# Attention with a small FFN on one core: group 0 as a list of its own, maxima from high parts and 13 tiles ahead, loop written out

## The edit

The hardware loop is written out in Python, so all four batches have code of their own. The order of the first group is a new list: projections 2 (tiles 1 to 3) and 3, turns of groups 1 and 2, the low-rank weight products and the turn of xn of batch 1. The first maxima (all 16 of group 0 and the first three of group 1) are taken from the high parts of q and k alone. The other maxima run 13 tiles ahead of the scores instead of 16, VectorE reduces them as the first thing in a slot after the normalisation, and the rows of maxima are turned at slots 13 and 5 instead of 9 and 0. The two rows of maxima and the head turn that start group 0 use banks of `pv_ps`. FFN block f of batch 0 runs in group f + 1. GpSimd's first rotation waits until VectorE's is done.

```diff
-STEP_0 = {0: ("proj", 0), 1: ("proj", 1), 2: ("proj", 2), 3: ("turn_1", 0), 4: ("turn_1", 1), 5: ("maxrow", 1),
-          6: ("xn_turn", 1), 7: ("turn_1", 2), 8: ("ffn1", 0), 9: ("proj", 3), 10: ("maxrow", 0), 11: ("turn", 0),
-          12: ("turn", 1), 13: ("ffn_turn", 0), 14: ("turn", 2), 15: ("ffn2", 0)}
+SCRATCH = {1: ("ffn1", 0), 2: ("turn", 0), 3: ("turn", 1), 4: ("proj", 0), 5: ("maxrow", 1), 6: ("proj", 1),
+           7: ("proj", 2), 8: ("proj", 3), 9: ("ffn_turn", 0), 10: ("out_turn", 0), 11: ("out_turn", 1),
+           12: ("turn", 2), 13: ("maxrow", 0), 14: ("out", 0), 15: ("ffn2", 0)}
+MAX_AHEAD = 13
+GROUP_0 = {0: [("proj", 2, 1)], 1: [("proj", 2, 2)], 2: [("proj", 2, 3)], 3: [("proj", 3, 0)], 4: [("proj", 3, 1)],
+           5: [("proj", 3, 2)], 6: [("maxrow", 0, 1), ("turn", 1, 0)], 7: [("proj", 3, 3), ("turn", 1, 1)],
+           8: [("turn", 1, 2)], 9: [("xn_turn", 1)], 10: [("lora", 0)], 11: [("lora", 1)], 13: [("turn", 2, 0)],
+           14: [("turn", 2, 1), ("maxrow", 1, 0)], 15: [("turn", 2, 2)]}
+GROUP_0_MAX = {0: [(0, 6), (0, 7)], 2: [(0, 8), (0, 9)], 3: [(0, 10), (0, 11)], 4: [(0, 12), (0, 13)],
+               5: [(0, 14), (0, 15)], 8: [(1, 0), (1, 1)], 9: [(1, 2)], 10: [(1, 3)], 11: [(1, 4), (1, 5)],
+               12: [(1, 6), (1, 7)], 13: [(1, 8)], 14: [(1, 9), (1, 10)], 15: [(1, 11), (1, 12)]}
+def block_of(b, g):
+    f = g - 1 if b == 0 else g
+    return f if 0 <= f < FB else None
...
-            body("first", 0)
-            with eng.Fori(1, B - 1) as b:
-                body("mid", b)
-            body("last", B - 1)
+            for b in range(B):
+                for g in range(1 if b == 0 else 0, GROUPS):
+                    body(b, g)
...
+            def max_tile_hi(m, s, rounded):
+                head, rows = s // NT, slice((s % NT) * P, (s % NT + 1) * P)
+                pe.wait_ge(hi_ready, 6 * m + rounded)
+                wait(pe, max_done, m * SLOTS + s - 1)
+                nc.tensor.matmul(max_ps[s % 2][:], q_hi[m][0:64, head, rows], k_hi[m][0:64, :], start=True,
+                                 stop=True).then_inc(max_full, 1)
...
+            project(early["proj", 2, 0], 2, 0)
+            keep_busy(10, score_ps[0][:])
+            for j in (1, 0):
+                turn_heads(early["turn", 0, j], 0, 0, j)
+            for t in range(NT):
+                last = nc.tensor.transpose(pv_ps[1][:, t * P:(t + 1) * P], rotated[0][:, t, P:2 * P], ident[:])
+            last.then_inc(early_turn_full, 1)
+            keep_busy(2, score_ps[0][:])
+            for s in range(NT):
+                first_max_tile(s)
+            keep_busy(3, score_ps[0][:])
+            first_max_row(0)
+            first_max_tile(4)
+            first_max_tile(5)
+            keep_busy(6, score_ps[1][:])
...
+            pool.wait_ge(rotated_ready, 1)
+            rotate(1, last_two(1), 1, squares_done=True)
...
+                    ahead = n * SLOTS + s + MAX_AHEAD
+                    if ahead < B * GROUPS * SLOTS:
+                        max_tile(ahead // SLOTS, ahead % SLOTS)
```

More of the change, by code:

```diff
@@ L260, in attention_ffn @@
[L260 to L277, removed]
+        o_tok1 = o_tok[1][:].rearrange("p a b -> p (a b)")
+        q_int = o_tok1[:, 0:2 * FB * D].bitcast(I32)
+        deq_w = o_tok1[:, 0:2 * FB * D]
+        h01 = h_all[:, 0:2, :].rearrange("p a b -> p (a b)")
+        scale_rep = h01[:, 0:2 * FB * D]
@@ new lines, in attention_ffn @@
+        la = [y_tok[0:R, :, :], h01[0:R, 2 * FB * D:8 * D].rearrange("r (i d) -> r i d", d=D)]
+        lb = w_ffn[0:R, :, :]
+        EARLY = [("xn_turn", 0)] + [("proj", g, t) for g in range(2) for t in range(NT)]
+        EARLY += [("proj", 2, 0), ("turn", 0, 1), ("turn", 0, 0)]
+        EARLY += [use for s in range(SLOTS) for use in GROUP_0.get(s, [])]
+        early = {use: Use(n) for n, use in enumerate(EARLY)}
+        later = {}
+        for b in range(B):
+            for g in range(GROUPS):
+                for s in range(SLOTS):
+                    use = scratch_use(b, g, s) if b or g else None
+                    if use:
+                        later[b, g, s] = use + (Use(len(EARLY) + len(later)),)
@@ L279, in full, with use_at, scratch_at @@
+        epi = [Use(len(EARLY) + len(later) + n) for n in range(4)]
+        def use_at(b, g, s):
+            return later.get((b, g, s), (None, None, None))
+        def scratch_at(b, g, s):
+            return later[b, g, s][2]
         def full(eng, u):
@@ L355, in body @@
[L355 to L384, removed]
@@ L391, in _ @@
+            copy_hi(0, 0)
+            copy_hi(0, 1)
+            place_first(0, max_first[:])
+            place_first(1, max_row[0][0:NT, :])
             load_x(2)
             load_x(3)
-            batches(sp, body)
+            place_max(early["maxrow", 0, 1], 0, 1)
+            copy_hi(1, 0)
+            copy_hi(1, 1)
+            read(sp, early["lora", 1])
+            load(w_o, wo, w_o_in)
+            place_max(early["maxrow", 1, 0], 1, 0)
+            copy_hi(2, 0)
+            copy_hi(2, 1)
@@ new lines, in body @@
+            def body(b, g):
+                n = b * GROUPS + g
+                if g == 1 and b > 0:
+                    read(sp, scratch_at(b, 1, 0))
+                    sp.dma_start(out[b - 1].rearrange("(t p) d -> p t d", p=P), out_tok[:]).then_inc(out_stored, 16)
+                if n + 2 < B * GROUPS:
+                    copy_hi(n + 2, 0)
+                place_max(scratch_at(b, g, 5), g, 1)
+                if g == 3:
+                    if b == 0:
+                        read(sp, scratch_at(b, 3, 0))
+                    else:
+                        sp.wait_ge(out_stored, 16 * b)
+                    sp.dma_start(out_tok[:], x[b].rearrange("(t p) d -> p t d", p=P)).then_inc(x_again, 16)
+                if n + 2 < B * GROUPS:
+                    copy_hi(n + 2, 1)
+                if n + 1 < B * GROUPS:
+                    place_max(scratch_at(b, g, 13), (g + 1) % GROUPS, 0)
@@ L394, in _ @@
+            batches(body)
             read(sp, epi[3])
@@ L469, in next_xn, with last_two, body @@
                                         ALU.subtract).then_inc(ln_shifted, 1)
-            rotate(1, (pro["proj", 1, NT - 2], pro["proj", 1, NT - 1]), 1, squares_done=True)
+            def last_two(g):
+                return [early["proj", g, t] for t in (NT - 2, NT - 1)]
+            pool.wait_ge(rotated_ready, 1)
+            rotate(1, last_two(1), 1, squares_done=True)
             next_xn(1)
[L473 to L480, removed]
-                    if kind == "first" and 0 < g < B - 1:
-                        next_xn(g + 1)
-                    proj = (2, 9) if step_0 else (6, 7)
-                    if step_0 or use_at(kind, b, g, 7):
-                        rotate(n + 3, [use_at(kind, b, g, s)[2] for s in proj], (g + 3) % 2, squares_done=step_0)
-            batches(pool, body)
+            rotate(2, last_two(2), 0, squares_done=True)
+            rotate(3, last_two(3), 1, squares_done=True)
+            def body(b, g):
+                f = block_of(b, g)
+                if f is not None:
+                    ffn_power(b * FB + f)
+                if b == 0 and g < B - 1:
+                    next_xn(g + 1)
+                n = b * GROUPS + g
+                if n + 3 < B * GROUPS:
+                    rotate(n + 3, [scratch_at(b, g, s) for s in (7, 8)], (g + 3) % 2)
+            batches(body)
         @block.scalar
@@ L630, in _, with body @@
-            batches(act, body)
+            def body(b, g):
+                n = b * GROUPS + g
+                for s in range(SLOTS):
+                    exp(n, s)
+                    if b == 0 and g < B - 1 and s == 13:
+                        normalise_x(g + 1)
+                    if g == 0 and s == 0:
+                        copy_h0(b)
+                    if g == 1 and s == 0 and b < B - 1:
+                        if b == 0:
+                            read(act, early["xn_turn", 1])
+                        nc.scalar.activation(xn_hi[:], xn_t[:, (b + 1) * L:(b + 2) * L], ACT.Copy).then_inc(xn_hi_ready, 1)
+                    if b == 0 and g == 1 and s == 4:
+                        act.wait_ge(w_o_in, 16)
+                        nc.scalar.activation(w_o_hi[:], w_o, ACT.Copy).then_inc(w_o_hi_ready, 1)
+                    what, arg, u = use_at(b, g, s)
+                    if what == "proj":
+                        copy_raw(u, (g + 3) % GROUPS, arg)
+                    elif what == "turn":
+                        round_hi(u, (g + 2) % GROUPS, arg)
+                    elif what == "maxrow":
+                        copy_max(u, n if arg else n + 1, arg)
+                    elif what == "out_turn":
+                        round_o(u, arg)
+                    elif what == "ffn_turn":
+                        f = block_of(b, g)
+                        nc.scalar.activation(act_t, full(act, u)[:], ACT.Gelu, bias=bet[:, f:f + 1],
```

(135 more changed lines are left out.)

533 lines of the change are left out of this document (204 added, 329 removed).

## What the kernel has to compute

```python
q = (xn @ Wq.T).reshape(b, 512, 16, 64)           # 16 heads, 4 key/value heads
k, v = ((xn @ W.T).reshape(b, 512, 4, 64) for W in (Wk, Wv))
q, k = rope(rms_norm(q, q_norm_w)), rope(rms_norm(k, k_norm_w))
scores = einsum('bhqd,bhkd->bhqk', q, repeat(k, 4))         # no further scale
attn = softmax(scores) @ repeat(v, 4)
attn_out = attn.reshape(b, 512, 1024) @ Wo.T
h = xn
for blk in range(3):        # weights are 4-bit, dequantised, plus a rank-32 product
    y = gelu(layernorm(lin(h, 2 * blk)) )
    h = lin(y, 2 * blk + 1) + h
out = x + attn_out + h
```

## Where the time went without the edit

| | |
|---|---|
| timed runs | 599.07 us (598.53 to 599.12) |
| profiled execution: own time / span | 603.2 us / 601.4 us |
| busy PE, DVE, ACT, POOL | 94%, 65%, 53%, 47% |
| chain that ended last | PE 85%, DVE 8%, ACT 3%, issue 2%, DMA 1% |
| granted clock of PE, mean | 0.966 |
| granted clock by slices of 15.0 us | 0.8 to 0.9 from 15 to 90 us; 0.7 and 0.8 from 286 to 316 us; 0.8 from 331 to 346 us; else full but for the last |

### One profiled run, no edit

How to read it: one execution, slowest core, us unless ns; L and a number is a source line. 1 busy time by engine, 2 the same in 40 slices (tenths; PEclk the granted TensorE clock), 3 DMA queues, 4 the chain that set the end, 5 groups by cost and what they waited for, 6 DMA issues and landing times.

```text
span 601.4 us, 10377 instructions
## 1 busy us (share of the span) xinstructions
PE 564.7 (94%) x3679; PEld 498.5 (83%) x3679; DVE 388.9 (65%) x777; ACT 320.5 (53%) x623; POOL 284.0 (47%) x171
## 2 busy tenths in 40 slices
PE   3667989999999999999999999999999999999996
PEld 2445879899899989899798998989798998889894
DVE  6874678667666667676556667666757766665322
ACT  3545475857554655657244574646454564636341
POOL 4887191927447380927319084563809183000000
PEclk9888889999999999999789899999999999999997
DMA  8030010000001000100001000010001000010000
GB/s 196 18 87 19 19 35 19 20 19 2 19 18 37 19 19 19 37 19 1 18 19 39 20 13 6 19 36 19 19 19 36 19 19 16 4 36 1 19 1 17
DMA packets 11155, 15.31 MB, mean 25 GB/s; under 512 B 1408, under 2 KB 8352, under 8 KB 11104
## 3 DMA queue, kind: packets, MB, share of 16 engines
q1 hardware_dynamic: 11104, 14.63, 10.8%
HBM read 5.05 MB, written 1.05 MB: 10 GB/s over the span
## 4 chain that ended last, share of the span: by engine, by line
PE 85%; DVE 8%; ACT 3%; issue 2%; DMA 1%; POOL 0%; DVEq 0%; POOLq 0%
PE pv_ps L699 34%; PE score_ps L689 11%; PE max_ps L671 10%; PE score_ps L690 9%; PE scratch_ps L646 7%; DVE neg_max L894 2%; PE scratch_ps L812 2%; PE scratch_ps L652 2%; PE scratch_ps L654 2%; PE scratch_ps L653 2%; PE scratch_ps L823 2%; PE scratch_ps L720 1%; PE scratch_ps L722 1%; PE scratch_ps L721 1%; DMA q_split<-q_hi 1%
## 5 line engine op out<-in xcount | busy, mean ns | idle before, releaser
L699 PEld LDWEIGHTS pv_ps<-v_one,probs 128*128 128x128 f32 x2048 | 271.1, 194 | 15.7 <-issue 3.1
L524 ACT ACTIVATE probs<-score_ps 128x512 f32<-128x512 f32 x256 | 152.6, 596 | 225.5 <-PE score_ps L690 224.7
L699 PE MATMUL pv_ps<-v_one,probs 128*128 128x65 f32 x2048 | 259.7, 271 | 0.0
L894 DVE TENSOR_REDUCE neg_max<-max_ps 128x1 f32<-128x512 f32 x256 | 173.3, 687 | 72.6 <-PE max_ps L671 69.6
L689 PE MATMUL score_ps<-q_split,k_hi 128*128 128x512 f32 x256 | 124.2, 485 | 1.5 <-issue 1.5
L671 PE MATMUL max_ps<-k_hi,q_split 128*128 128x512 f32 x256 | 118.2, 469 | 6.8 <-DMA q_split<-q_hi 5.0
L690 PE MATMUL score_ps<-q_hi,k_lo 65*128 65x512 f32 x256 | 102.8, 401 | 0.0
L438 POOL TENSOR_TENSOR rotated<-raw 128x1280 f32<-128x1280 f32 x12 | 27.8, 2320 | 119.0 <-ACT v_one L494 119.0
L671 PEld LDWEIGHTS max_ps<-k_hi,q_split 128*128 128x128 f32 x256 | 49.8, 196 | 21.1 <-DVE neg_max L894 6.7
L888 DVE TENSOR_TENSOR q_split<-scratch_ps,q_hi 64x512 fp32r<-64x512 f32 x64 | 44.1, 690 | 23.0 <-ACT q_hi L508 22.4
L446 POOL TENSOR_TENSOR rms_rs<-sum_eps,minus_half 128x20 f32<-128x20 f32 x15 | 53.1, 3542 | 1.2
(11 more groups left out here) (110 smaller groups left out, 648.5 us busy)
## 6 DMA issues: line engine op xcount, KB each, us to landing
q_split<-q_hi SPq DMA_DIRECT2D x32, 256.0 KB, 3.0
out_tok<-x SPq DMA_DIRECT2D x5, 256.0 KB, 3.1
out<-out_tok SPq DMA_DIRECT2D x4, 256.0 KB, 3.4
xn_t<-w_proj SPq DMA_DIRECT2D x1, 576.0 KB, 7.7
h<-x SPq DMA_DIRECT2D x2, 256.0 KB, 4.6
o_tok<-wo SPq DMA_DIRECT2D x1, 512.0 KB, 3.5
q_hi<-max_row SPq DMA_DIRECT2D x31, 4.0 KB
probs<-qweights SPq DMA_DIRECT2D x1, 384.0 KB, 6.2
```

What stands on the lines that cost most here:

```text
L524: nc.scalar.activation(probs[s // NT % 2][:, s % NT, :], score_ps[s % 2][:], ACT.Exp).then_inc(exp_done, 1)
L699: last = nc.tensor.matmul(pv_ps[hd % 2][:, c * 65:(c + 1) * 65], probs[hd % 2][:, kc, c * P:(c + 1) * P], v_one[slot][:, kc, :], start=(kc ...
L894: nc.vector.tensor_reduce(neg_max[slot][:, s:s + 1], max_ps[s % 2][:], AX.X, ALU.max, negate=True).then_inc(max_done, 1)
```

## On the chip

Run time went down by 0.6%.

In twenty runs of each the kernel before took 600.91 us (597.48 to 606.87) and the changed one 597.33 us (595.39 to 601.91). The ratio is 0.994 with a 95% interval of 0.9912 to 0.9968: faster by 0.6%, where 586 us (2.2%) was forecast and 578 us was given as the lower end, 596 us as the upper. Times are medians of all executions of a kernel, and ratios leave out those over 1.5% above its fastest.

The account below looks back on a forecast made before the run. The prediction took TensorE to bound the kernel from group 1 on, with group 0 losing time to waits and a lowered clock. It summed 599.1 - 5 - 10 - 2 + 3 = 585 us and predicted 586 us, 578 to 596.

Parts of the forecast that it names:

- TensorE bounds the groups from 1 on, so only matmuls moved into them count: Groups 1 on: TensorE busy almost without a gap, about 105 matmuls in 15 us at full clock.
- what it gives back: Full stages and group 0: moved FFN matmuls and maxima cost 1.7 us, 9 projection matmuls 1.3 us, 3 us in all.
- Group 1 starts 15 us earlier: Group 0: a gain of 15 us, 5 us before the first exponential and 10 us from shrinking waits.
- Five of them because group 0's maxima no longer wait for the copy by DMA: Before group 0's first exponential: no 3.12 us wait for q's copy, less projection work ahead; some 5 us earlier.
- Ten because FFN block 0 and three tiles of maxima leave group 0: Group 0, 45 to 90 us: less work shrinks the waits; two thirds of 15 us lost come back, 10 us.
- Slack for the maxima and no loop are worth 2 us together: Maxima with three slots of slack and no loop avoid some gaps of 1.44 and 1.50 us and lost clock: 2 us.
- Fetching written-out code for the first time could eat the gain: Batches 1 to 3: a 1.5 us gap per group, group 0 bound by GpSimd; about 604 us; slower by over 0.2%: 0.10.

## Looking back

### Why the prediction was wrong

The change made the kernel faster by only 0.6% (ratio 0.994, 0.9912 to 0.9968) because its new order made TensorE wait for VectorE in each of groups 1 to 12: twice in the ten of them that hold an FFN block, once in the two that do not. The changed kernel sums squares on VectorE (1.48 us) in slot 11, behind the wait for Gelu and ahead of the two splits, in which VectorE takes the low part of a result from a scratch bank and so frees it; the row of maxima in slot 13 and the output projection in slot 14 then wait for a bank. With that sum put back in slot 10, and nothing else, the kernel took 578.76 us (ratio to the old kernel 0.9638, 0.9561 to 0.9715). In the traces groups 1 to 14 took 485.4 us with the sum in slot 11 and 465.4 us with it in slot 10. These 20.0 us are 1.0 to 1.4 us in each of seven groups with an FFN block, 3.0 to 3.1 us in each of the first groups of batches 1 to 3, where the clock fell behind the wait, and 0.7 us in each of the two groups without an FFN block. Against the old kernel's profiled execution they ate a gain of 15.9 us in group 0 and 8.3 us from the loop almost whole.

Point by point:

- *TensorE bounds the groups from 1 on, so only matmuls moved into them count.* This step failed. It holds for the old order, but the prediction priced what it gives back by matmuls alone (3 us, of which 1.7 us for those moved into the steady groups) and did not follow, slot by slot, what VectorE and ScalarE do in the new order, though the change moves Gelu, the sum of squares, the maxima and the bank uses there. That chain cost 20.0 us. The lines read showed TensorE full because in the old order a chain of VectorE and ScalarE just fitted beneath it. The matmuls themselves are not what failed: an FFN block is 14 of them in the trace, not 9, but with the sum back in slot 10 groups 1 to 14 took 465.4 us, 0.8 us more than in the old kernel written out (464.6 us).
- *Group 1 starts 15 us earlier.* Right in sum: 73.7 against 89.6 us, 15.9 us, in one execution of each. It is not the same in every execution: in the others with the same code for group 0 it starts at 73.3 to 77.9 us, and in one at 91.1 us.
- *Five of them because group 0's maxima no longer wait for the copy by DMA.* The first exponential did come earlier, at 31.9 us instead of 38.7 us, but that did not carry to the end. With these maxima after the copy again (sum of squares in slot 10) the first scores came 3.8 us later, group 1 0.8 us later, and the time was 579.41 beside 578.76 us.
- *Ten because FFN block 0 and three tiles of maxima leave group 0.* Not shown. What a run did show is that the early maxima of group 1, the three taken from high parts alone, are needed: without them the version with the sum in slot 10 rose by some 12 us, from 578.76 to 590.51 us, with a wait of 2.5 us and half clock from 55 to 80 us. Put alone into the old kernel they brought no difference that the runs show (593.49 against 594.57 us), so their worth depends on the rest of the new order. How the 15.9 us divide beyond that stays open; the moved FFN block was not tried by itself.
- *Slack for the maxima and no loop are worth 2 us together.* Too small for the loop: written out alone, the old kernel took 594.57 us (ratio 0.9882, 0.9805 to 0.9959), some 5 us. In the profiled executions 15.9 us and 2 us would not have outweighed the 20.0 us, so that the direction came out as forecast was in part luck. Of the slack no run shows a gain, and none changes the 13 tiles alone: reducing the maxima last in a slot gave 599.32 us (ratio to the old kernel 0.9978, 0.9931 to 1.0026), and the old kernel written out has groups as short as the repaired new one (34.0 and 33.8 us for group 4).
- *Fetching written-out code for the first time could eat the gain.* It did not; written-out code was faster. The gain was eaten, but by a chain on other engines, which the prediction had not named.

The place of the sum is no flaw in itself: moved from slot 10 to 11 in the old kernel it cost nothing (594.24 against 594.57 us). It costs where the chain behind it ends after TensorE wants the bank. Taking Gelu's table loads away shortens the same chain at its other end (584.35 us); that Gelu stands one slot nearer to the output turn was not undone by itself in any run. Moving the sum still later, behind the split of slot 12, trades the wait for a worse one, for GpSimd's rotation (693.41 us). Repaired, the change is worth 3.6%. With one more move of the same kind in group 0 (additions on VectorE ahead of that group's sum) the kernel took 576.84 us (ratio 0.9539, 0.9474 to 0.9603), which the intervals do not part from the repaired version.

### What to carry to other kernels

Where one engine is full, a new order of the others is priced by the chain behind each buffer it will ask for: list what the producing engine does, in its queue's order, from its last wait to the release, and compare that end with the time at which the buffer is wanted. Long work without an urgent reader belongs into the idle time ahead of a wait, as the sum of squares did ahead of the output turn, and has both an earliest and a latest place. A gain at the start is not a gain at the end: read the lead at several points along the span.

### What the runs showed of the hardware

A wait of TensorE was followed by a loss several times its length, through the clock. One wait of 2.5 us at 50 to 55 us, where TensorE was busy for 2.54 of 5 us, was followed by a granted clock of 0.50 (the 1.2 GHz level) from 55 to 80 us, in which it did 19 to 22 matmuls in 5 us against 39 at full clock, and the kernel took some 12 us longer. Its row read busy all that time. That the wait alone did it is not shown: with the sum of squares at the end of slot 11 the clock was also at 0.50 from 58 to 70 us, and TensorE had been busy for 8.58 of the 9 us before.

Waits of 0.4 and 0.7 us in the changed kernel left the clock at full in most groups. In the first groups of batches 1 to 3 the same waits cost 3.0 to 3.1 us instead of 1.4 us or less, with the granted clock at half behind slot 14's wait (columns: length, busy us and count of TensorE's matmuls and weight loads, VectorE, ScalarE, GpSimd, then the granted clock, DMA share and GB/s):

```profile
209.00:211.00 2.00, 1.29 (x5) 0.83 (x4) 1.60 (x3) 0.60 (x1) 1.92 (x2) 0.84 0.11 27
211.00:213.00 2.00, 2.00 (x6) 1.52 (x6) 0.00 (x0) 0.00 (x0) 2.00 (x1) 0.50 0.00 0
213.00:215.00 2.00, 2.00 (x12) 1.80 (x11) 1.29 (x2) 0.11 (x1) 2.00 (x2) 0.81 0.00 0
```

A switch of ScalarE's tables cost the load alone, 1.28 us: in group 3 the two loads and Gelu between them took 3.4 us, from 164.26 to 167.63 us.
